# Score tiles taken from the widest to the narrowest, and the attention gate moved to GpSimd, in an eight-batch transformer layer on one core

## The chip, the core and the metric

The kernel runs on one core of a Trainium2 chip. TensorE (PE in the profile) multiplies matrices and transposes; VectorE (DVE), ScalarE (ACT) and GpSimd (POOL) work element by element; SyncE (SP) issues the loads and stores. Each engine takes its own instructions in the order in which they are written, and they meet only at semaphores. The metric is the device time of one execution in microseconds; lower is better.

## What is computed

For each of 8 batches of 512 tokens with 512 features: a layer norm with a shift and a scale made from a condition vector, attention with compressed queries and keys (16 heads of 128, and 64 rotated dimensions beside them) under a causal mask, a gate, and the input added; then a second layer norm, a dense layer and 8 small experts of which each token takes two, a second gate, and an add.

```python
h = _layernorm(x) * (1 + ca) + sa
kv_c = x @ W_kvd + b_kvd;  q_c = x @ W_qd + b_qd          # inside attention, x is h
q = concat([queries_c, rope(queries_r)]);  k = concat([keys_c, rope(keys_r)])
scores = einsum('bhqd,bhkd->bhqk', q, k) * scale           # masked above the diagonal
probs = softmax(scores);  ctx = einsum('bhqk,bhkd->bhqd', probs, values)
x = x + ga * (ctx @ W_o + b_o)
h = _layernorm(x) * (1 + cb) + sb
gate = top two of softmax(h @ router_w.T + router_b), renormalised
result = h @ base_w.T + base_b + 2 * sum over experts of (gate * (h @ A)) @ B
x = x + gb * result
```

## The kernel before

Everything is written out by hand, engine by engine, with a counter for each semaphore. The 512 tokens of a batch are 4 row tiles of 128, numbered 0 to 3. Because of the causal mask, the scores of row tile i are (i + 1) x 128 columns wide: tile 0 has 128 columns, tile 3 has 512. A batch has 16 heads in 4 groups of 4; head j of a group is worked on while head j + 1's scores are made.

One score tile goes through a chain. TensorE makes the scores in a bank `sk[i]` (`score`, five matmuls). VectorE adds the mask, takes the row minimum and makes the bias (`score`, L1266 and L1269). ScalarE takes the exponential and sums it (L936). VectorE takes the reciprocal of the sum (`reciprocal`, L1277). GpSimd multiplies the tile by it (`normalise`, L1781). TensorE transposes it, one matmul for each 128 columns (`turn`, L418). ScalarE copies the rounded part to `pT` (L943) and VectorE the remainder (L1283), and the bank is free. When all four tiles of a head are turned, `context` (12 matmuls) multiplies by the values. Meanwhile `query` (9 matmuls) makes the query of a head two ahead; ScalarE and VectorE write its two parts to `qa` (L898, L1206), and the first `score` of that head waits for them.

`turn`, `context`, `query`, `project`, `spin`, `feature` and the like all write to a ring of four banks `mb`. `m_bank` hands them out in turn, and TensorE waits until the user four places earlier has been read out by VectorE (the semaphore `m_free`).

The first group of a batch (`first`) has nothing but heads to work on. The middle groups have the output projection of the group before (`project`, 12 matmuls for each row tile) and the rotated parts of the next group (`spin`) spread through them. The last group (`last`) has four projections in its first quarter, then the next batch's normed features (`feature`, transposes) and latents. Behind the last group comes the border between two batches: `spin`, the last four projections, the gate and the added tokens, the second layer norm (`residual_stats`, `rstd_of`, `normed`), the first two queries of the next batch, the features, head 0's scores, the experts (`expert`), the dense layer (`base`), and the output (`ffn_out`). Then the next first group begins with head 0's turns.

SyncE loads the weights and stacks the rotated parts of each head (`pack`: four copies from `rr` to `q2` and `kk`, of 128 and 256 KB). `score` of a head waits for its stack too. Each load waits for the readers of what it overwrites, in the order in which SyncE's loads are written.

Of the kernel before, what the change touches and what calls it, by code (L numbers as in the profile page):

```python
# [21 lines left out]
NT = S // P  # L22
# [71 lines left out]
RINGS = dict(m=4)  # L94

def build(nc, x, inputs, consts, b_o, wmod, w_qd, w_kvd, heads_w, w_qr, w_kr, base_wT, ffn_a, ffn_b,
          f_row, out):
    with ExitStack() as ctx:
# [106 lines left out]
        def scratch(name, shape):  # L205
# [15 lines left out]
                 "h_mod rot_sum rot_hi rot_lo ln_var ln_rstd ln_xn ln_step res_step res_sum mod_b "  # L221
# [6 lines left out]
         h_mod, rot_sum, rot_hi, rot_lo, ln_var, ln_rstd, ln_xn, ln_step, res_step, res_sum, mod_b,  # L228
# [68 lines left out]
        def _(pe):  # L297
# [97 lines left out]
            def score(j, i, after_y=False):  # L395

                if i == 0:
                    pe.wait_ge(m_free, pl.since(("q", j % 2)))
                    pe.wait_ge(pack_in[j % 2], 64 * (pl.at("s") // (2 * NT) + 1))
                q, w = slice(i * P, (i + 1) * P), (i + 1) * P  # L400
                if after_y:
                    pe.wait_ge(y_mul, pl.at("y", i + 1))
# [33 lines left out]
            def project(t):  # L436
# [10 lines left out]
                pl.done("project")  # L447
                if t == NT - 1:
# [70 lines left out]
            for i in range(NT):  # L519
                score(0, i)  # L520

            def group(n, first, last, more):
# [4 lines left out]
                turn(0, 0)  # L527
                turn(0, 1)
                if first:
                    turn(0, 2)  # L530
                    turn(0, 3)
                    query(h0 + 2)
                    for i in range(NT):
                        score(1, i, after_y=True)
                    spin(n + 1, QQ, 1)
                elif not last:
                    score(1, 0)
                    score(1, 1)
                    spin(n + 1, KK, 0)
                    turn(0, 2)  # L540
                    score(1, 2)
                    spin(n + 1, KK, 1)
                    turn(0, 3)
                    score(1, 3)
                    query(h0 + 2)
                    spin(n + 1, QQ, 0)
                else:
                    score(1, 0)
                    score(1, 1)
                    turn(0, 2)  # L550
                    score(1, 2)
                    turn(0, 3)
                    score(1, 3)
# [7 lines left out]
                turn(1, 0)  # L561
                turn(1, 1)
                score(2, 0)
# [3 lines left out]
                score(2, 1)  # L567
                if not first and not last:
                    spin(n + 1, QQ, 1)
                elif last and more:  # L570
                    feature(1)
                elif last:
                    project(0)
                turn(1, 2)
                score(2, 2)
                if last and more:
                    feature(2)
                turn(1, 3)
                score(2, 3)
# [11 lines left out]
                turn(2, 0)  # L591
                turn(2, 1)
                score(3, 0)
                score(3, 1)
                if last and not more:
                    project(2)
                turn(2, 2)
# [1380 lines left out]
```

## Time and profile before

| | us |
|---|---|
| median of three runs | 2100.14 (2096.25 to 2100.39) |
| the profiled execution | 2098.68 |
| its span, from the first to the last instruction | 2096.8 |
| TensorE busy | 2015.1 |
| VectorE busy | 1409.5 |
| ScalarE busy | 849.0 |
| GpSimd busy | 806.5 |
| mean granted clock of TensorE | 0.989 of 2.4 GHz |

The profiled execution is 1.5 us shorter than the median. TensorE's busy time counts a matmul from its start to its modelled end, and neighbours overlap: in a dense stretch matmuls of 512 columns start 0.23 us apart, though each is listed with 0.39 us. So idle time in its timeline is idle time, and busy time is an upper bound of its work. From the first group's query of one batch to that of the next the trace has 243.7 us.

### The profile page before, as it was taken

To read this page: it belongs to the slowest core of one execution; us is meant where nothing else is said; L and a number is where in the kernel's file an instruction comes from. 1 tells how busy PE (TensorE), PEld (TensorE's weight loads), DVE (VectorE), ACT (ScalarE), POOL (GpSimd) and SP (SyncE) were. 2 spreads that over 40 slices of the span, in tenths; PEclk is the share of its full clock that TensorE was granted. 3 is DMA by queue.
4 is the path that set the end of the run, shared out by engine and by line. 5 is a ranking of instruction groups with operands and counts; after the bars stand their busy time and mean duration, and the time that the engine had idled before them with its cause. 6 is when DMAs were issued, how large, how long until landed. Compare 5 with 4: busy or idle time off the path is not lost.

```text
span 2096.8 us, 31380 instructions
## 1 busy us (share of the span) xinstructions
PE 2015.1 (96%) x10860; PEld 1685.4 (80%) x10860; DVE 1409.5 (67%) x4077; ACT 849.0 (40%) x2155; POOL 806.5 (38%) x889
## 2 busy tenths in 40 slices
PE   5889999999999999999999999999999999999987
PEld 1448888888878888888878888788887888788876
DVE  4457667676776666776676767776667767766654
ACT  2325433354434444254433444244442544334431
POOL 2124434444244442444244442444434542444422
PEclk9999999999999999999999999999999999999998
DMA  8977553565554653575635654546635655456541
GB/s 323 370 260 190 160 150 130 162 154 155 164 176 118 185 150 126 153 179 146 171 124 150 161 155 153 177 131 172 162 130 149 166 154 165 136 150 156 153 142 58
DMA packets 111668, 344.06 MB, mean 164 GB/s; under 512 B 13954, under 2 KB 14114, under 8 KB 109464
## 3 DMA queue, kind: packets, MB, share of 16 engines
q1 hardware_dynamic: 108360, 330.95, 54.7%
q0 software_dynamic: 3152, 11.10, 1.4%
q8 instruction: 89, 1.46, 0.3%
q14 instruction: 67, 0.55, 0.1%
HBM read 211.90 MB, written 29.43 MB: 115 GB/s over the span
## 4 chain that ended last, share of the span: by engine, by line
PE 82%; DVE 10%; ACT 4%; DMA 2%; issue 1%; POOL 0%; SPq 0%; POOLq 0%; DVEq 0%
PE mb L312 17%; PE mb L314 16%; PE mb L313 16%; PE mb L418 6%; PE sk L312 5%; PE sk L314 5%; PE sk L313 5%; PE sk L407 3%; PE sk L406 3%; DVE pT L1283 1%; DMA acc<-in_wmod 1%; PE mb L484 1%; ACT pr L936 1%; DVE sk L1266 1%; ACT mb L905 1%; DVE acc L1333 1%
## 5 line engine op out<-in xcount | busy, mean ns | idle before, releaser
L1781 POOL TENSOR_TENSOR pr<-pr,rsm 128x128 f32<-128x128 f32 (+3 forms) x512 | 368.6, 720 | 872.2 <-DVE rsm L1277 865.7
L936 ACT ACTIVATE pr<-sk,nb 128x128 f32<-128x128 f32 (+3 forms) x512 | 270.2, 528 | 419.2 <-DVE nb L1269 418.6
L1283 DVE TENSOR_TENSOR pT<-mb,pT 128x128 fp32r<-128x128 f32 (+3 forms) x512 | 236.1, 483 | 52.3 <-ACT pT L943 48.6
L1266 DVE CUSTOM_DVE_ANT_0 sk<-sk,cst 128x128 f32<-128x128 f32 (+3 forms) x512 | 248.6, 486 | 2.9 <-PE sk L407 2.9
L943 ACT ACTIVATE pT<-mb 128x128 fp32r<-128x128 f32 (+3 forms) x512 | 203.3, 437 | 96.6 <-PE mb L418 87.9
L418 PE MATMUL mb<-cst,pr 128*128 128x128 f32 x1280 | 202.6, 276 | 8.4 <-POOL pr L1781 6.6
L312 PE MATMUL sk<-kvT,qa 128*128 128x128 f32 (+3 forms) x512 | 190.3, 372 | 9.9 <-DVE hT L1204 6.4
L1206 DVE SCALAR_TENSOR_TENSOR qa<-mb,qbias,qa 128x512 fp32r<-128x512 f32 x128 | 95.0, 746 | 129.9 <-ACT qa L898 129.9
L418 PEld LDWEIGHTS mb<-cst,pr 128*128 128x128 f32 x1280 | 149.0, 141 | 28.0 <-DVE pT L1283 7.3
L312 PE MATMUL mb<-pT,kvr 128*128 128x512 f32 (+3 forms) x512 | 160.8, 314 | 10.1 <-DVE pT L1283 10.1
L314 PE MATMUL mb<-pT,kvr 128*128 128x512 f32 (+3 forms) x512 | 165.8, 324 | 0.0
L314 PE MATMUL sk<-kvT,qa 128*128 128x128 f32 (+3 forms) x512 | 165.7, 324 | 0.0
L313 PE MATMUL mb<-pT,kvr 128*128 128x512 f32 (+3 forms) x512 | 165.5, 323 | 0.0
L407 PE MATMUL sk<-kk,q 128*128 128x128 f32 (+3 forms) x512 | 165.4, 323 | 0.0
L313 PE MATMUL sk<-kvT,qa 128*128 128x128 f32 (+3 forms) x512 | 165.0, 322 | 0.0
L406 PE MATMUL sk<-kk,q 128*128 128x128 f32 (+3 forms) x512 | 164.6, 322 | 0.0
L898 ACT ACTIVATE qa<-mb,qbias 128x512 fp32r<-128x512 f32 x128 | 87.8, 686 | 166.2 <-PE mb L314 165.8
L312 PE MATMUL mb<-qcT,wp 128*128 128x512 f32 x384 | 154.7, 403 | 0.0
L1269 DVE TENSOR_SCALAR nb<-nmx,cb 128x1 f32<-128x1 f32 x512 | 139.9, 273 | 18.5
L314 PE MATMUL mb<-qcT,wp 128*128 128x512 f32 x384 | 152.2, 396 | 0.0
L313 PE MATMUL mb<-qcT,wp 128*128 128x512 f32 x384 | 152.0, 396 | 0.0
L1776 POOL TENSOR_TENSOR rr<-rr 128x512 fp32r<-128x512 f32 x108 | 140.7, 1323 | 28.7 <-ACT rr L931 28.7
(215 smaller groups left out, 4900.6 us busy)
## 6 DMA issues: line engine op xcount, KB each, us to landing
kk<-rr SPq DMA_DIRECT2D x256, 256.0 KB, 4.7
wvo<-wvo_d SPq DMA_DIRECT2D x32, 2048.0 KB, 8.1
wp<-wp_d SPq DMA_DIRECT2D x129, 384.0 KB, 4.5
q<-rr SPq DMA_DIRECT2D x256, 128.0 KB, 3.9
wr<-wr_d SPq DMA_DIRECT2D x33, 768.0 KB, 5.8
xn<-in_x SPq DMA_DIRECT2D x16, 1024.0 KB, 9.2
pT<-base_d SPq DMA_DIRECT2D x8, 2048.0 KB, 7.8
rr<-in_heads_w SPq DMA_DIRECT2D x16, 576.5 KB, 7.1
```

Of the source, the lines that this page charges most:

```text
L312: nc.tensor.matmul(o, a[HI], b[HI], start=first, stop=False, skip_group_check=True)
L313: nc.tensor.matmul(o, a[HI], b[LO], start=False, stop=False, skip_group_check=True)
L314: return nc.tensor.matmul(o, a[LO], b[HI], start=False, stop=last, skip_group_check=True)
L406: nc.tensor.matmul(ps, q2[:, j % 2, q], kk[:, j % 2, HI, 0:w], start=False, stop=False, skip_group_check=True)
L407: nc.tensor.matmul(ps, q2[:, j % 2, q], kk[:, j % 2, LO, 0:w], start=False, stop=True, skip_group_check=True).then_inc(s_full, 1)
L418: mm = nc.tensor.transpose(ps[:, k * P:(k + 1) * P], pr[:, j % 2, o + k * P:o + (k + 1) * P], idf)
L936: nc.scalar.activation(pr[:, j % 2, o:o + w], sk[i][:, 0:w], ACT.Exp, bias=nb[:, j % 2, i:i + 1], scale=-1.0, accum_out=sm[:, j % 2, i:i + ...
L943: nc.scalar.activation(pTv[:, HI, 0:i + 1, i * P:(i + 1) * P], mb[pl.slot("m")][:, 0:w].rearrange("p (k n) -> p k n", n=P), ACT.Copy).then ...
L1266: nc.vector.tensor_tensor_reduce(ps, ps, maskt[:, S - w:S], -SCALE, 3.0e38, ALU.add, ALU.min, nmx[:, j % 2, i:i + 1]).then_inc(s_min, 1)
L1283: nc.vector.tensor_tensor(pTv[:, LO, at[0], at[1]], mb[pl.slot("m")][:, 0:w].rearrange("p (k n) -> p k n", n=P), pTv[:, HI, at[0], at[1]], ...
L1776: nc.gpsimd.tensor_tensor(dst[LO], tmp[:, kind, half, :], dst[HI], ALU.subtract).then_inc(rot_lo, 1)
L1781: nc.gpsimd.tensor_tensor(pr[:, j % 2, o:o + w], pr[:, j % 2, o:o + w], rsm[:, j % 2, i:i + 1].broadcast_to([P, w]), ALU.mult).then_inc(p_ ...
```

## The change

In all attention code the row tiles are taken in the order 3, 2, 1, 0 (the tuple `TILES`), so the widest tile of a head is scored, reduced, exponentiated, normalised and turned first. The turns are now in two pairs instead of one pair and two single ones. In the first group, ScalarE's copy of the query (`query(h0 + 3)`, `query(h0 + 4)`) stands behind the last exponential of the head. The output and the dense layer are made in the same falling order. `gated` and the add of the tokens (`residual`) move: in the last group GpSimd multiplies the projections collected so far by the gate and adds the tokens, and at the border VectorE gates only the new projection, in its bank, and adds the sum (`gated_project`). SyncE issues the two stacks of the next batch's first heads ahead of the experts' weights.

```diff
+TILES = tuple(reversed(range(NT)))
...
-                if i == 0:
+                if i == TILES[0]:
                     pe.wait_ge(m_free, pl.since(("q", j % 2)))
                     pe.wait_ge(pack_in[j % 2], 64 * (pl.at("s") // (2 * NT) + 1))
...
-                turn(0, 0)
-                turn(0, 1)
+                turn(0, 3)
+                turn(0, 2)
                 if first:
-                    turn(0, 2)
-                    turn(0, 3)
+                    turn(0, 1)
+                    turn(0, 0)
                     query(h0 + 2)
...
-                for t in range(NT):
-                    if t % 2 == 0:
-                        pe.wait_ge(m_free, pl.at("m", t // 2 - 1))
+                pe.wait_ge(m_free, pl.at("m"))
+                for t in TILES:
...
+                if more:
+                    pack(NH * (b + 1))
+                    pack(NH * (b + 1) + 1)
                 sp.wait_ge(m_full, told["project", n0 + NG - 1])
                 sp.dma_start(cxT[:, 0:2 * NF].bitcast(F32), ff_d.rearrange("p k n -> p (k n)")).then_inc(ff_in, 16)
                 if more:
-                    pack(NH * (b + 1))
-                    pack(NH * (b + 1) + 1)
                     wvo_load(n0 + NG)
...
-            def gated(t):
+            def gated_project(t):

                 if t == 0:
                     dve.wait_ge(gab_in, pl.at("batch") * 16 + 16)
+                ps = mb[pl.slot("m")][:, :]
+                dve.wait_ge(m_full, pl.at("m", 1))
+                nc.vector.tensor_tensor(ps, ps, gab[:, 0, :], ALU.mult).then_inc(res_step, 1)
+                dve.wait_ge(res_step, pl.at("res", 1))
+                dve.wait_ge(res_sum, pl.at("res", 1))
+                nc.vector.tensor_tensor(acc[:, t, :], ps, acc[:, t, :], ALU.add).then_inc(m_free, 1)
+                pl.done("project", "summed")
...
+            def gated(n, t):
+
+                if t == 0:
+                    pool.wait_ge(gab_in, (n // NG + 1) * 16)
+                pool.wait_ge(m_free, told["project", n - 1, t])
+                nc.gpsimd.tensor_tensor(acc[:, t, :], acc[:, t, :], gab[:, 0, :], ALU.mult).then_inc(res_mul, 1)
...
+                gated(n0 + NG - 1, 2)
+                gated(n0 + NG - 1, 3)
+                for t in range(NT):
+                    residual(n0 + NG - 1, t, pl.at("batch") * 32 + (48 if more else 32))
```

How instructions stand on ScalarE in the second head of a first group, before: `pT<-mb` are the copies of the turns, `pr,sm<-sk,nb` the exponentials with their width last, `rr<-rr` the rounded rotated parts, `qa<-mb,qbias` the query of the head that is scored next.

```order
L943 ACTIVATE pT<-mb 128x2x128
L936 ACTIVATE pr,sm<-sk,nb 128x128
L943 ACTIVATE pT<-mb 128x3x128
L936 ACTIVATE pr,sm<-sk,nb 128x256
L943 ACTIVATE pT<-mb 128x4x128
L931 ACTIVATE rr<-rr 128x512 x2
L898 ACTIVATE qa<-mb,qbias 128x512
L936 ACTIVATE pr,sm<-sk,nb 128x384
L931 ACTIVATE rr<-rr 128x512 x2
L936 ACTIVATE pr,sm<-sk,nb 128x512
```

And after the change, from the same place (the second turn) to the same place (the query):

```order
L945 ACTIVATE pT<-mb 128x3x128
L938 ACTIVATE pr,sm<-sk,nb 128x512
L945 ACTIVATE pT<-mb 128x2x128
L945 ACTIVATE pT<-mb 128x128
L933 ACTIVATE rr<-rr 128x512 x2
L938 ACTIVATE pr,sm<-sk,nb 128x384
L938 ACTIVATE pr,sm<-sk,nb 128x256
L933 ACTIVATE rr<-rr 128x512 x2
L938 ACTIVATE pr,sm<-sk,nb 128x128
L900 ACTIVATE qa<-mb,qbias 128x512
```

The query's copy moves from the seventh place to the last: behind all four exponentials and both pairs of rotated parts.

VectorE at the border, the first row tile, before: `acc<-mb,acc` collects a projection, `acc<-acc,gab` gates it, `kvr<-mb` copies values of the next batch.

```order
L1300 TENSOR_TENSOR acc<-mb,acc 128x512
L1333 TENSOR_TENSOR acc<-acc,gab 128x512
L1222 CAST kvr<-mb 128x512
L1300 TENSOR_TENSOR acc<-mb,acc 128x512
L1333 TENSOR_TENSOR acc<-acc,gab 128x512
L1339 BN_STATS stats<-acc 128x6
```

After:

```order
L1332 TENSOR_TENSOR mb<-mb,gab 128x512
L1335 TENSOR_TENSOR acc<-mb,acc 128x512
L1341 BN_STATS stats<-acc 128x6
L1195 COPY tiny<-tiny 128x1
L1343 BN_AGGR mv<-stats 128x2
L1344 TENSOR_SCALAR ve<-mv 128x1
```

The gate now works on the bank, the add follows it, and the statistics follow at once.

SyncE at the border, before: `pT<-base_d` and `cxT<-ff_d` are the dense layer's and the experts' weights, `q<-rr` and `kk<-rr` the stacks of the next heads.

```order
L865 DMA pT<-base_d 128x4096
L752 DMA wr<-wr_d 128x1536
L869 DMA cxT<-ff_d 128x2112
L792 DMA q<-rr 64x1x512
L793 DMA kk<-rr 64x1x1024
L792 DMA q<-rr 64x1x512
```

After:

```order
L793 DMA q<-rr 64x1x512
L794 DMA kk<-rr 64x1x1024
L793 DMA q<-rr 64x1x512
L794 DMA kk<-rr 64x1x1024
L873 DMA cxT<-ff_d 128x2112
L749 DMA wvo<-wvo_d 128x4x1024
```

These are the last four of the eight copies of two stacks; all eight now stand ahead of `cxT<-ff_d`, and before they stood behind it.

## Rows read from the trace of the kernel before

**Rows 1.** The page: busy time by engine, and the shares of the chain that ended last.

```profile
PE 2015.1 (96%) x10860; PEld 1685.4 (80%) x10860; DVE 1409.5 (67%) x4077; ACT 849.0 (40%) x2155; POOL 806.5 (38%) x889
...
PE 82%; DVE 10%; ACT 4%; DMA 2%; issue 1%; POOL 0%; SPq 0%; POOLq 0%; DVEq 0%
```

**Rows 2.** Timeline of TensorE, first group of a batch: start us, us, instruction [idle before].

```profile
886.34 1.25 PE L418 MATMUL mb<-cst,pr 128*128 128x128 f32 x10
887.57 0.47 PE L312 MATMUL mb<-qcT,wp 128*128 128x512 f32 x1
...
896.90 0.51 PE L418 MATMUL mb<-cst,pr 128*128 128x128 f32 x3
...
905.18 0.52 PE L418 MATMUL mb<-cst,pr 128*128 128x128 f32 x3
...
908.56 0.63 PE L418 MATMUL mb<-cst,pr 128*128 128x128 f32 x4 [0.51 <-POOL pr L1781]
...
913.07 0.47 PE L312 MATMUL mb<-pT,kvr 128*128 128x512 f32 x1 [0.62 <-DVE pT L1283]
```

**Rows 3.** Timeline of TensorE, last group of that batch and the border behind it.

```profile
1054.17 0.55 PE L418 MATMUL mb<-cst,pr 128*128 128x128 f32 x3 [0.16 <-DVE hT L1204]
...
1073.37 0.47 PE L312 MATMUL mb<-pT,kvr 128*128 128x512 f32 x1 [0.41 <-DVE pT L1283]
...
1101.89 0.30 PE L312 MATMUL sk<-kvT,qa 128*128 128x128 f32 x1 [1.18 <-DVE hT L1204]
...
1105.56 0.23 PE L312 MATMUL mb<-cxT,hT 128*128 128x136 f32 x1
```

**Rows 4.** ScalarE's groups by form: shapes xcount | busy us, mean ns | idle before.

```profile
L936 ACT ACTIVATION_READ_ACCUMULATOR pr<-sk,nb 128x1 f32 x512 | 99.5, 194 | 0.0
...
L898 ACT ACTIVATE qa<-mb,qbias 128x512 fp32r<-128x512 f32 x128 | 87.8, 686 | 166.2 <-PE mb L314 165.8
L943 ACT ACTIVATE pT<-mb 128x512 fp32r<-128x512 f32 x128 | 76.2, 596 | 9.8 <-PE mb L418 8.7
L936 ACT ACTIVATE pr<-sk,nb 128x384 f32<-128x384 f32 x128 | 74.4, 581 | 120.7 <-DVE nb L1269 120.5
L931 ACT ACTIVATE rr<-rr 128x512 fp32r<-128x512 f32 x128 | 73.8, 631 | 50.5 <-POOL rr L1770 49.2 <-DMA kk<-rr 0.9 <-PE sk L509 0.3
...
L936 ACT ACTIVATE pr<-sk,nb 128x128 f32<-128x128 f32 x128 | 47.0, 367 | 146.1 <-DVE nb L1269 145.6
```

**Rows 5.** VectorE's groups by form.

```profile
L1269 DVE TENSOR_SCALAR nb<-nmx,cb 128x1 f32<-128x1 f32 x512 | 139.9, 273 | 18.5
...
L1206 DVE SCALAR_TENSOR_TENSOR qa<-mb,qbias,qa 128x512 fp32r<-128x512 f32 x128 | 95.0, 746 | 129.9 <-ACT qa L898 129.9
...
L1283 DVE TENSOR_TENSOR pT<-mb,pT 128x512 fp32r<-128x512 f32 x128 | 87.4, 683 | 11.5 <-ACT pT L943 11.5
...
L1266 DVE CUSTOM_DVE_ANT_0 sk<-sk,cst 128x256 f32<-128x256 f32 x128 | 54.1, 423 | 0.0
...
L1333 DVE TENSOR_TENSOR acc<-acc,gab 128x512 f32<-128x512 f32 x32 | 33.0, 1030 | 1.7
```

**Rows 6.** GpSimd's add of the tokens, by form.

```profile
L1795 POOL TENSOR_TENSOR acc<-acc,xn 128x512 f32<-128x512 f32 x32 | 41.3, 1291 | 29.4 <-DVE acc L1333 29.4
```

**Rows 7.** Timeline of SyncE at the border: the experts' load, the first head's last stack.

```profile
1091.67 0.32 SPq L869 DMA_DIRECT2D cxT<-ff_d  x1
...
1093.96 1.37 SPq L793 DMA_DIRECT2D kk<-rr  x1
```

**Rows 8.** Waits of TensorE: us in total, times, longest us.

```profile
PE mb L320 <- DVE xn L1347: 6.0, 1, 6.0
```

**Rows 9.** Timeline of TensorE at the start, the first score.

```profile
146.95 0.30 PE L312 MATMUL sk<-kvT,qa 128*128 128x128 f32 x1 [1.93 <-DMA kk<-rr]
```

**Rows 10.** Windows: us, busy by engine, granted clock (share of 2.4 GHz), DMA.

```profile
147.00:151.00 4.00, 4.00 (x19) 3.71 (x20) 2.34 (x11) 1.25 (x5) 1.34 (x3) 0.68 0.90 228
890.00:930.00 40.00, 38.87 (x234) 34.42 (x234) 31.34 (x105) 22.97 (x65) 17.88 (x23) 1.00 0.66 162
```

More of the change, by code:

```diff
@@ L518, in _ @@
             pe.wait_ge(bias_ev, 1)
-            for i in range(NT):
+            for i in TILES:
                 score(0, i)
@@ L566, in group @@
                     feature(0)
[L567 to L571, printed above, removed]
                 elif last:
                     project(0)
-                turn(1, 2)
+                elif not first:
+                    spin(n + 1, QQ, 1)
                 score(2, 2)
                 if last and more:
+                    feature(1)
+                turn(1, 1)
+                turn(1, 0)
+                score(2, 1)
+                if last and more:
                     feature(2)
-                turn(1, 3)
-                score(2, 3)
+                score(2, 0)
                 if not first and not last:
@@ L1043, in group @@
                 context(n, 0)
+                turn(3)
+                turn(2)
                 if first:
+                    score(2, 3)
+                    turn(1)
                     turn(0)
+                    spun(n + 1, KK)
+                    score(2, 2)
+                    score(2, 1)
+                    spun(n + 1, QQ)
+                    score(2, 0)
+                    query(h0 + 3)
+                elif not last:
+                    pl.done("spin")
+                    score(2, 3)
@@ L1048, in group @@
                     turn(1)
+                    turn(0)
+                    spun(n + 1, KK)
+                    score(2, 2)
+                    score(2, 1)
                     score(2, 0)
-                    turn(2)
+                    pl.done("project")
+                    query(h0 + 3)
+                elif more:
+                    feature(0, 0)
+                    score(2, 3)
+                    feature(1, 0)
+                    turn(1)
+                    turn(0)
+                    score(2, 2)
+                    feature(2, 0)
@@ L1598, in group @@
                     turn(0)
[L1599 removed]
+                    reciprocal(2, 2)
+                    score(2, 1)
                     score(2, 0)
[L1601 to L1603 removed]
+                    reciprocal(2, 1)
+                    query(h0 + 3)
                     reciprocal(2, 0)
[L1605 to L1610 removed]
@@ L1627, in group @@
-                    if last and more:
-                        feature(3)
-                    elif last:
-                        project(1, n % NG == 1)
-                context(n, 1)
+                    project(1, fresh)
+                context(n, 1)
+                turn(3)
+                turn(2)
+                score(3, 3)
+                score(3, 2)
+                reciprocal(3, 3)
+                if last and not more:
+                    project(2, fresh)
+                turn(1)
```

511 lines of the change are left out of this document (235 added, 276 removed).

## The prediction

> **What bounds the kernel now.** I began with the page's busy shares and its chain. TensorE is busy for 2015.1 us of a span of 2096.8, and the chain of what ended last lies 82% on TensorE, 10% on VectorE, 4% on ScalarE and none on GpSimd [rows 1]. So the kernel is bound by TensorE's instructions and by the few places where TensorE waits. The change takes no matmul away and adds none, so only waits of TensorE, and its clock, can move the time. I therefore read TensorE's timeline through one whole batch and looked for idle time in brackets. In the middle groups there is none. The first group has 0.51 and 0.62 us, with about 0.3 more lost in refilling behind them: 1.45 in all [rows 2]. The last group has 0.16 and 0.41; the border has 1.18 and smaller ones [rows 3]. The 1.18 is put down to `hT`, but it lies in front of head 0's score, which also waits for its stack: that stack is issued at 1093.96, 2.3 us behind the experts' load at 1091.67 [rows 7], and lands just ahead of the score. So a batch of 243.7 us holds only some 4 us of waits, and the kernel before can be made shorter by no more than about 1.5%. How much can be added by a worse order is open upward. That is why most of what follows is on what becomes late.
>
> **First group (8 times).** Here TensorE has nothing but heads, and a head's step takes 905.18 - 896.90 = 8.28 us [rows 2]. For each head, the query must be copied by ScalarE (0.686) and then by VectorE (0.746) before the next head's first score [rows 4, 5]. Before, ScalarE's copy stands seventh in the head, ahead of the exponentials of 384 and 512; now it is last. I lay the chain out from the start of the head's first turn. TensorE makes the scores of the widest tile first, and VectorE hands over its bias 3.6 us after that start (an estimate, counted along the scores and VectorE's copies of the head before). Then ScalarE and VectorE alternate: exponential of 512 with its sum 0.69 + 0.19 (an estimate: 384 took 0.58 and 128 took 0.37, so 0.11 for each 128 more [rows 4]), two copies `pT` of 3 and 1 blocks 0.66 together, two `rr` 1.26, exponential of 384 0.58, bias for 256 (row minimum 0.42, bias 0.27) [rows 5], exponential of 256 0.47 by the same steps, two more `rr` 1.26, exponential of 128 0.37, then `qa` 0.69 and VectorE's `qa` 0.75 [rows 4, 5]. With the accumulator reads that stand between the exponentials (0.19 each), less what overlaps on the two engines, I get 7.1 us, so the query is ready at 3.6 + 7.1 = 10.7. TensorE wants it at 8.28 + 0.76 (the two turns ahead of the score) = 9.04. It waits 1.7 us. From one query to the next the same chain is 9.95 long against 8.3, so a second wait of 1.65 comes at the next head; the third does not come, since the group ends. Against the 1.45 that go, the group is 1.9 longer: 8 x 1.9 = +15.2 us. Both ends: if VectorE and ScalarE keep up after all, the 1.45 go and nothing comes (-1.45); if nothing overlaps, two waits of 2.5 come (+3.6). I take +1.9 because the chain's durations are rows and only the overlap is mine.
>
> **The query behind the four first turns (7 times).** The query takes the bank that the first turn filled. Before, that is the narrow tile, read out early, and the query begins 1.23 us after the turns begin [rows 2]. Now the first turn is the four-block one, of 512 columns. From 886.34 on: four blocks 0.63 [rows 2], ScalarE's copy 0.60 [rows 4], VectorE's 0.68 [rows 5], and three hand-overs, 0.2: 888.44 against 887.57, so +0.87, x 7 = +6.1. The bounds are 0 (another user is late too) and +1.2.
>
> **Last group (7 times).** The four projections are collected by VectorE, and the query behind the second quarter takes the bank of feature 1. I have that bank free 6.65 us after the first turn, TensorE arrives at 5.6: +1.1, and +0.1 at feature 2. The 0.16 (0.31 with refilling) goes [rows 3]. Net +0.9 x 7 = +6.3, with bounds of -0.25 and +1.3.
>
> **Border (7 times).** This is the part that gains. VectorE's gate worked on memory for 1.03 us [rows 5]; now it works on the bank, for which I take the 0.69 of the like-sized read of a bank (`pT<-mb,pT`, 0.683 [rows 5]), and it falls to one tile after another. GpSimd's add of 1.29 [rows 6] no longer stands between two steps of VectorE. The two stacks are issued some 4 us earlier, since the rotated remainders come ahead of the adds and the experts' load behind the stacks, so the 1.18 goes [rows 3, 7]. What is left is 0.55 at feature 2 (the bank of the next batch's query) and 0.2 at the experts: -1.7 x 7 = -11.9. The experts' load comes later by the stacks' eight issues. I estimate that it lands near 1100. TensorE uses it first at 1105.56 [rows 3], and some 1.7 earlier after the change, 1103.8, so 3 to 4 us of cover are left; if they went, each microsecond beyond would cost 7. Bounds: -2.4 and 0.
>
> GpSimd's 32 multiplications, 32 x 1.29 = 41 us by the row of its add [rows 6], I cost at nothing: it is busy for 38% [rows 1], and they stand in the last group, where no exponential waits for it at that place. The Trainium skill, in "GPSIMD Engine Reference", section "4. When to use GPSIMD", says that elementwise work on two inputs is about twice as slow there as on VectorE. Rows 5 and 6 agree, 1.29 beside 0.69. If the multiplications came onto the path, the difference of 0.6 would give 32 x 0.6 = +19 us.
>
> **Middle groups, start and end.** My count of the middle groups in the new order leaves 0.9 to 1.3 us of slack in front of each wait, and 0.0 is what I take (bounds 0 and +0.3 in each of 16). The start has waits of its own for turns, -1.2. The end of the last batch has one wait of 6.0 us for `xn` [rows 8] and smaller ones; the shorter steps of gate and add take 1.9 off it, the stack-free end 1.8 more: -3.7.
>
> **Sum.** +15.2 + 6.1 + 6.3 - 11.9 - 1.2 - 3.7 = +10.8. From the profiled execution's 2098.7 that is 2109.5; that execution is 1.4 us below the median of the runs shown (2100.1), so I say 2110.
>
> **Rivals.** *The waits do not appear; faster.* One mechanism: in the first group VectorE's and ScalarE's chains overlap more than I allow, so that the query's copy is done before 9.04. It decides at 1.7 us of 7.1. Then 8 x -1.45 = -11.6, the query's bank costs 0 to +6.1, the last group is at its low end of -1.8, and the border and both ends keep -16.8. That is 2098.7 - 30.2 = 2069 without the bank's cost and 2075 with it; with the border at half it is near 2081, with half of the waits back 2089. For it: ScalarE is only 40% busy over the whole. Against: in the first group ScalarE is busy 22.97 of 40 us and VectorE 31.34 of 40 [rows 10], the latter alone nearly 80%, and they alternate.
>
> *The waits cost the clock; slower still.* At the start TensorE waits 1.93 us for a stack [rows 9], and in the 4 us behind it the granted clock is 0.68, between its two levels of 1.2 and 2.4 GHz; a first group with its 0.51 and 0.62 shows 1.00 over 40 us [rows 10]. "TensorE: Matmul & The Clock Gate", Part 1, of the Trainium skill says that the engine runs at half rate by default, that activity frees it and that idleness brings it back. Rows 9 and 10 agree as far as they go. My waits of 1.7 us are nearly as long as the one at the start, but they come after steady work, unlike it. The dip at the start costs (1 - 0.68) x 4 = 1.3 us. If 4 to 8 of the 16 waits of first groups bring one, it is +5 to +10, thus 2115 to 2120.
>
> *No net change.* About half of the waits come: +15.2 and +6.1 and +6.3 become some 0 to +16, against -16.8: 2098 to 2100.
>
> *The experts' load is late at the border.* The stacks' wait of 1.18 goes, but the load uses up its cover of 3 to 4 us and comes 1 us too late: +7 on top of the forecast, 2117. It is the smallest of the cases, and I count it with the clock's.
>
> **How the numbers follow.** The forecast (2104 to 2116) has 0.42, the clock or the late load 0.16, no net change 0.18, faster 0.24. A difference of 0.2% (4.2 us) is about what can be told from none. Faster: 0.24, same: 0.18, slower: 0.42 + 0.16 = 0.58. The range of 2088 to 2122 leaves out some 0.13 of the faster case and 0.05 of the clock's.
>
> **What would show it right or wrong.** In the changed kernel's timeline of TensorE: two waits of 1.6 to 1.7 us in each first group, before the first score of heads 3 and 4 of the batch, released by VectorE's `qa`; one of about 0.8 behind the first four turns; 1.1 at the last group's query; no wait before head 0's score at the border. The copies of turns and rotated parts on ScalarE then stand between the last bias and `qa`. A granted clock below 1.00 in a first group would show the second rival. The forecast is wrong if the waits before the scores in first groups are below 0.8 us, if a middle group waits at all, or if the first instruction of the experts waits for its load.

## The result, and the profile after

The changed kernel takes 2112.5 us (median of 4 runs, 2111.0 to 2113.4), the kernel before 2100.3: the ratio is 1.0061, with a 95% interval of 1.0045 to 1.0077. That is 12.2 us slower; the forecast was 2110, from 2088 to 2122. The profiled execution took 2113.4 with a span of 2111.5, so 14.7 more than the span before. The difference between the two profiles is what can be accounted for; two executions of one kernel differ by some us as well (the four of the changed kernel by 2.4, the four before by 4.9).

The page of the changed kernel, busy times and shares of the chain, to be read beside [rows 1]:

```profile
PE 2019.9 (96%) x10860; PEld 1694.2 (80%) x10860; DVE 1405.6 (67%) x4077; ACT 842.0 (40%) x2155; POOL 835.5 (40%) x921
...
PE 82%; ACT 7%; DVE 6%; DMA 2%; issue 2%; POOL 0%; SPq 0%; POOLq 0%; ACTq 0%; DVEq 0%
```

TensorE still holds 82% of the chain. ScalarE has gone from 4% to 7% in it, and VectorE from 10% to 6%: the place of the new waits is already visible here, although ScalarE is busy for less time than before. GpSimd has 32 instructions more, is 29 us busier, and less than half a percent of the chain lies on it.

The waits of TensorE in the changed kernel (total us, times, longest us), the largest behind the setup:

```profile
PE sk L313 <- DVE qa L1204: 21.8, 16, 2.5
...
PE mb L313 <- DVE hT L1202: 11.2, 17, 0.9
PE mb L313 <- DVE pT L1281: 9.7, 15, 1.4
...
PE mb L321 <- DVE xn L1349: 4.6, 1, 4.6
```

The first line is the forecast's main term, a score that waits for `qa`: two in each first group of batches 1 to 7, one of 2.53 us in batch 0, and a small one (0.41) in the last batch's last group. The wait for `xn` was 6.0 and is 4.6 [rows 8].

TensorE's timeline in batch 3 of the changed kernel (start us, us, instruction, idle before):

```profile
891.33 1.25 PE L419 MATMUL mb<-cst,pr 128*128 128x128 f32 x10
893.44 0.47 PE L313 MATMUL mb<-qcT,wp 128*128 128x512 f32 x1 [0.85 <-DVE pT L1281]
...
902.76 0.95 PE L419 MATMUL mb<-cst,pr 128*128 128x128 f32 x7
...
913.47 0.50 PE L313 MATMUL sk<-kvT,qa 128*128 128x512 f32 x1 [1.50 <-DVE qa L1204]
...
923.49 0.50 PE L313 MATMUL sk<-kvT,qa 128*128 128x512 f32 x1 [1.19 <-DVE qa L1204]
...
1056.62 0.48 PE L313 MATMUL mb<-qcT,wp 128*128 128x512 f32 x1 [0.86 <-DVE hT L1202]
...
1107.59 0.66 PE L321 MATMUL mb<-cst,xn 128*128 128x128 f32 x4 [0.20 <-DVE qa L1204]
1108.00 0.48 PE L313 MATMUL sk<-kvT,qa 128*128 128x512 f32 x1
...
1111.66 0.28 PE L313 MATMUL mb<-cxT,hT 128*128 128x136 f32 x1
...
1113.27 0.33 PE L313 MATMUL mb<-cxT,hT 128*128 128x136 f32 x1 [0.43 <-DVE hT L1202]
```

From top to bottom: 0.85 at the query behind the four turns; 1.50 and 1.19 in front of the first scores of two heads; 0.86 at the last group's query; 0.20 at the border, and no idle time in front of head 0's first score, where the kernel before had 1.18 [rows 3]; at the bottom the experts' first matmul without a wait, and 0.43 a little behind it, for the last quarter of the features that they read. The 0.51 and 0.62 of [rows 2] are gone.

ScalarE in the head that ends in the 1.50, and VectorE's last step:

```profile
906.35 0.69 ACT L938 ACTIVATE pr<-sk,nb 128x512 f32<-128x512 f32 x1 [1.92 <-DVE nb L1267]
906.94 0.19 ACT L938 ACTIVATION_READ_ACCUMULATOR pr<-sk,nb 128x1 f32 x1
907.03 0.54 ACT L945 ACTIVATE pT<-mb 128x256 fp32r<-128x256 f32 x2
907.45 1.16 ACT L933 ACTIVATE rr<-rr 128x512 fp32r<-128x512 f32 x2
908.49 0.59 ACT L938 ACTIVATE pr<-sk,nb 128x384 f32<-128x384 f32 x1
...
910.10 0.48 ACT L938 ACTIVATE pr<-sk,nb 128x256 f32<-128x256 f32 x1 [0.93 <-DVE nb L1267]
...
910.57 1.14 ACT L933 ACTIVATE rr<-rr 128x512 fp32r<-128x512 f32 x2
911.61 0.35 ACT L938 ACTIVATE pr<-sk,nb 128x128 f32<-128x128 f32 x1
...
911.95 0.68 ACT L900 ACTIVATE qa<-mb,qbias 128x512 fp32r<-128x512 f32 x1
```

```profile
912.67 0.75 DVE L1204 SCALAR_TENSOR_TENSOR qa<-mb,qbias,qa 128x512 fp32r<-128x512 f32 x1 [1.80 <-ACT qa L900]
```

ScalarE is idle for 1.92 us until the widest tile's bias comes, and then works, with one break of 0.93 us, until the query's copy, the last in the row. VectorE waits 1.80 us for that copy. TensorE began this head's turns at 902.76, so the bias came 3.6 us behind it, and the query was ready at 912.67 + 0.75 = 913.42, 10.7 behind it.

Where the 14.7 us lie is told by the first matmul of chosen queries, the same work in both programs. The stretches, in us; the first batch stands apart:

| stretch of a batch | before | after | difference |
|---|---|---|---|
| first group (query h0 + 2 to the next group's), batch 0 | 42.66 | 45.96 | +3.30 |
| first group, batches 1 to 7 | 41.48 | 43.28 | +1.81 |
| two middle groups | 98.23 | 98.10 | -0.13 |
| last group to the next batch's first query, mean of 7 | 66.29 | 66.84 | +0.55 |
| from there to the next query h0 + 2, mean of 7 | 37.48 | 37.21 | -0.27 |
| start, to the first query h0 + 2 | 156.02 | 154.44 | -1.58 |
| end, from the last group's query | 95.62 | 94.95 | -0.67 |

Summed: 3.30 + 7 x 1.81 - 8 x 0.13 + 7 x 0.55 - 7 x 0.27 - 1.58 - 0.67 = 14.6, the span's difference but for rounding. Batch 0 has 1.5 more than the others. Its wait is 2.53 long, and the clock fell behind it:

```profile
177.14 0.72 PE L313 MATMUL sk<-kvT,qa 128*128 128x512 f32 x1 [2.53 <-DVE qa L1204]
```

```profile
177.00:181.00 4.00, 3.86 (x12) 3.35 (x13) 3.96 (x10) 0.65 (x2) 0.77 (x1) 0.57 0.28 50
181.00:2050.00 1869.00, 1829.01 (x10114) 1575.10 (x10112) 1290.81 (x3786) 779.33 (x2032) 784.12 (x858) 1.00 0.54 152
```

The granted clock (third number from the end) is 0.57 in those 4 us, nearly the lower of the two levels, and 1.00 over the next 1869 us, with fourteen waits of 1.2 to 1.5 us in it.

Not every row of the table is an effect of the change. The start takes 151.6 to 154.4 us in four kernels that have the same instructions there (the changed kernel and runs 1, 3 and 5 below), the end 92.6 to 95.4, and the first group of batch 0 45.4 to 48.3 in the changed kernel and runs 3 and 5. The stretches of batches 1 to 7 agree within 0.1 us from batch to batch in the changed kernel.

### The profile page after: what moved, and what is told of

Same layout as the page of the kernel before. It is cut to its first block, busy times and chain, and to the rows that moved or that the text cites. A ratio compares the mean times of both kernels' runs of the same rounds, so it can differ in the third digit from the quotient of the medians.

```text
span 2111.5 us, 31420 instructions
## 1 busy us (share of the span) xinstructions
PE 2019.9 (96%) x10860; PEld 1694.2 (80%) x10860; DVE 1405.6 (67%) x4077; ACT 842.0 (40%) x2155; POOL 835.5 (40%) x921
## 4 chain that ended last, share of the span: by engine, by line
PE 82%; ACT 7%; DVE 6%; DMA 2%; issue 2%; POOL 0%; SPq 0%; POOLq 0%; ACTq 0%; DVEq 0%
PE mb L313 18%; PE mb L314 17%; PE mb L315 17%; PE mb L419 5%; PE sk L314 5%; PE sk L315 5%; PE sk L313 5%; PE sk L408 3%; PE sk L407 3%; ACT pr L938 2%; ACT mb L907 1%; DVE pT L1281 1%; ACT hT L910 1%; DVE sk L1264 1%; DVE hT L1202 1%
## 5 line engine op out<-in xcount | busy, mean ns | idle before, releaser
L1786 POOL TENSOR_TENSOR pr<-pr,rsm 128x512 f32<-128x512 f32 (+3 forms) x512 | 367.6, 727 | 886.8 <-DVE rsm L1275 886.8
L938 ACT ACTIVATE pr<-sk,nb 128x512 f32<-128x512 f32 (+3 forms) x512 | 270.7, 529 | 402.5 <-DVE nb L1267 399.0
L1264 DVE CUSTOM_DVE_ANT_0 sk<-sk,cst 128x512 f32<-128x512 f32 (+3 forms) x512 | 248.7, 486 | 10.1 <-PE sk L408 10.1
L945 ACT ACTIVATE pT<-mb 128x512 fp32r<-128x512 f32 (+3 forms) x512 | 195.3, 438 | 130.8 <-PE mb L419 123.5
L1281 DVE TENSOR_TENSOR pT<-mb,pT 128x512 fp32r<-128x512 f32 (+3 forms) x512 | 225.4, 482 | 13.6 <-ACT pT L945 8.4
L313 PE MATMUL sk<-kvT,qa 128*128 128x512 f32 (+3 forms) x512 | 177.7, 347 | 24.5 <-DVE qa L1204 21.8
L419 PE MATMUL mb<-cst,pr 128*128 128x128 f32 x1280 | 184.9, 275 | 2.1 <-POOL pr L1786 1.7
L314 PE MATMUL sk<-kvT,qa 128*128 128x512 f32 (+3 forms) x512 | 166.2, 325 | 0.0
L315 PE MATMUL sk<-kvT,qa 128*128 128x512 f32 (+3 forms) x512 | 165.7, 324 | 0.0
L408 PE MATMUL sk<-kk,q 128*128 128x512 f32 (+3 forms) x512 | 165.4, 323 | 0.0
L407 PE MATMUL sk<-kk,q 128*128 128x512 f32 (+3 forms) x512 | 165.3, 323 | 0.0
L315 PE MATMUL mb<-qcT,wp 128*128 128x512 f32 x384 | 151.6, 395 | 0.0
```

What stands on the lines that cost most here:

```text
L313: nc.tensor.matmul(o, a[HI], b[HI], start=first, stop=False, skip_group_check=True)
L314: nc.tensor.matmul(o, a[HI], b[LO], start=False, stop=False, skip_group_check=True)
L315: return nc.tensor.matmul(o, a[LO], b[HI], start=False, stop=last, skip_group_check=True)
L407: nc.tensor.matmul(ps, q2[:, j % 2, q], kk[:, j % 2, HI, 0:w], start=False, stop=False, skip_group_check=True)
L408: nc.tensor.matmul(ps, q2[:, j % 2, q], kk[:, j % 2, LO, 0:w], start=False, stop=True, skip_group_check=True).then_inc(s_full, 1)
L419: mm = nc.tensor.transpose(ps[:, k * P:(k + 1) * P], pr[:, j % 2, o + k * P:o + (k + 1) * P], idf)
```

## The experiments

My theory was that the loss is ScalarE's late copy (two waits for each first group), with the query behind the turns of a wide tile and the last group's query beside it, and that the border's part is a gain of its own. The rivals were the widest tile's chain on VectorE, GpSimd's multiplications, and the clock.

**1. ScalarE's copy of the query earlier.** Base: the changed kernel.

```diff
 # ScalarE, first group; the same for query(h0 + 4), and VectorE's part ahead of the reciprocal of tile 1
                     spun(n + 1, KK)
                     score(2, 2)
+                    query(h0 + 3)
                     score(2, 1)
                     spun(n + 1, QQ)
                     score(2, 0)
-                    query(h0 + 3)
```

> The changed kernel, but in first groups ScalarE copies the query (h0 + 3, h0 + 4) ahead of the exponentials of the two narrow tiles, and VectorE its part ahead of the reciprocal of tile 1. If the late place of ScalarE's copy makes the two waits of each first group (1.50 and 1.19 us before the first score of a head), both go or fall under 0.3: a first group takes 40.6 us from query to query and not 43.28, batch 0 loses its 2.53 us wait and the slow clock behind it, together about -23 us: 2090. Rival: the widest tile's own chain on VectorE (mask, minimum, bias, remainder) is the bound, and the copy's place is not: the waits stay above 0.8 us or appear at the turns of the next head, released by GpSimd, and the time is 2105 to 2112.

Measured: 2097.1 us, ratio to the kernel before 0.9976 (0.9960 to 0.9991), so 15.4 us less than the changed kernel's median. Both waits for `qa` are gone from the first groups of batches 1 to 7, but a first group takes 41.64, not 40.6: another wait has appeared.

```profile
911.55 0.33 PE L419 MATMUL mb<-cst,pr 128*128 128x128 f32 x1 [1.13 <-DVE hT L1206]
```

It stands at a turn of the next head, where the rival had put one, but VectorE ends it and not GpSimd: the turn waits for the bank of the context before it. VectorE does two remainders of the rotated query (`rr`, 910.89 at their end) ahead of the context's remainder, which ends at 911.5. Batch 0's first group is still at 46.35, as there is a 2.38 us wait in it that VectorE's `pT` ends. That wait did not lower the clock:

```profile
156.00:2050.00 1894.00, 1857.06 (x10275) 1598.82 (x10275) 1315.02 (x3847) 791.98 (x2063) 798.74 (x873) 1.00 0.55 154
```

So the cause of the two waits is shown; what taking them away is worth was over-estimated by a third (23 us against 15.4).

**2. Rising turns for head 0 of a batch.** Base: the changed kernel; the same on ScalarE and VectorE.

```diff
-                turn(0, 3)
-                turn(0, 2)
+                turn(0, 0 if first else 3)
+                turn(0, 1 if first else 2)
                 if first:
-                    turn(0, 1)
-                    turn(0, 0)
+                    turn(0, 2)
+                    turn(0, 3)
                     query(h0 + 2)
```

> The changed kernel, but in first groups the four turns of head 0 run from the narrowest to the widest; everything else falls. If the 0.85 us wait at the query behind them is the bank of the first turn, read out late because that tile is four blocks wide, the wait goes: 7 or 8 x -0.85 = -6 to -7 us, 2106. Rival: VectorE is late for another reason at that place (it still multiplies the dense layer's output), so that the wait stays at the query or moves to the context: 2112.

Measured: 2105.6 us, ratio 1.0026 (1.0009 to 1.0043). The stretch behind the border is 36.34 and not 37.21, so 0.87 less in each of 7 batches; the first group stays at 43.28. The wait at the query is gone and has not moved elsewhere, so the bank of the first turn, which a wide tile holds longer, is its cause.

**3. The experts' load ahead of the stacks again.** Base: the changed kernel.

```diff
-                if more:
-                    pack(NH * (b + 1))
-                    pack(NH * (b + 1) + 1)
                 sp.wait_ge(m_full, told["project", n0 + NG - 1])
                 sp.dma_start(cxT[:, 0:2 * NF].bitcast(F32), ff_d...).then_inc(ff_in, 16)
                 if more:
+                    pack(NH * (b + 1))
+                    pack(NH * (b + 1) + 1)
                     wvo_load(n0 + NG)
```

> The changed kernel, but SyncE issues the experts' load ahead of the two stacks of the next batch, as before the change. If the order on SyncE removed the wait before head 0's score at the border, it comes back with 0.6 to 1.2 us in each of 7 borders: +4 to +8 us, 2117 to 2120. Rival: the earlier rotated remainders on GpSimd removed it, and the order on SyncE is worth nothing: no wait there, 2112.

Measured: 2126.3 us, ratio 1.0116 (1.0081 to 1.0151), 13.8 more than the changed kernel. The wait before head 0's first score is there in all 7 borders. Two of them, in TensorE's timeline:

```profile
868.16 0.77 PE L313 MATMUL sk<-kvT,qa 128*128 128x512 f32 x1 [3.22 <-issue]
...
1116.19 0.47 PE L313 MATMUL sk<-kvT,qa 128*128 128x512 f32 x1 [1.59 <-DVE hT L1201]
```

SyncE's timeline in front of the second shows the order at work:

```profile
1106.11 0.32 SPq L870 DMA_DIRECT2D cxT<-ff_d  x1
1106.53 0.54 SPq L793 DMA_DIRECT2D q<-rr  x1
```

In the changed kernel the first stack goes out at 1095.68 for a query of the next batch at 1101.67, 6.0 us ahead of it; here at 1106.53 for 1108.02, 1.5 ahead. The waits are 1.59 to 1.86 in six borders and 3.22 in one, more than the 1.2 that I expected. And behind four of the seven the clock fell:

```profile
868.00:872.00 4.00, 3.84 (x14) 3.28 (x15) 1.36 (x4) 0.57 (x1) 0.00 (x0) 0.60 1.01 327
1117.00:1121.00 4.00, 4.00 (x19) 3.70 (x17) 2.38 (x6) 2.29 (x5) 0.00 (x0) 0.58 1.01 310
1612.00:1616.00 4.00, 4.00 (x17) 3.59 (x16) 1.91 (x5) 1.80 (x4) 0.00 (x0) 0.59 1.02 314
1861.00:1865.00 4.00, 4.00 (x21) 3.90 (x18) 2.81 (x8) 2.02 (x4) 0.00 (x0) 0.57 0.99 325
```

At a granted clock of 0.6 for 4 us each costs (1 - 0.6) x 4 = 1.6 us. So a wait of 1.6 to 1.9 us sometimes brings the clock down (1.59 did, 1.75 did not), and one of 1.5 did in none of the 7 cases in the changed kernel.

**4. The border's part alone, in the kernel before.** Gate and tokens on GpSimd in the last group, `gated_project` on VectorE at the border, the stacks ahead of the experts' load; tiles in rising order. The edit is that part of the diff, and `range(NT)` where the diff has `TILES`.

> The kernel before with one part of the change: gate and tokens on GpSimd in the last group, VectorE's gated add on the bank at the border, the stacks ahead of the experts' load; tiles in rising order as before. If the border's gain is its own, the waits of 1.18 and 0.37 us go in 7 borders and some 1 to 2 us at the last batch's second layer norm: -10 to -14 us against the kernel before, 2086 to 2090. Rival: the gain needs the falling order, or the gate on GpSimd holds back the exponentials' tiles in the last group: within 3 us of the kernel before, 2097 to 2103.

Measured: 2085.5 us, ratio 0.9925 (0.9902 to 0.9948), 14.7 below the 2100.2 of the kernel before beside it. The stretch behind the next batch's first query is 36.04, 1.44 less than before and 10.1 us in seven borders; groups are as before (41.46 for the first of batches 1 to 7). The rest of the 13.5 us between the two spans lies at the start (2.0) and the end (1.3), where the one wait for `xn` is 1.3 shorter (5.95 to 4.63) and the remainder is no more than what these stretches vary by. The first group's waits are those of [rows 2]:

```profile
902.24 0.63 PE L418 MATMUL mb<-cst,pr 128*128 128x128 f32 x4 [0.51 <-POOL pr L1781]
906.75 0.47 PE L312 MATMUL mb<-pT,kvr 128*128 128x512 f32 x1 [0.63 <-DVE pT L1285]
```

So the gain of the border needs nothing of the falling order. By the medians the change is a gain of 15 and a loss of 27.

Part of that gain may have a cause that I had not seen. In the kernel before, VectorE's multiplication by the gate has both operands in memory, and its 1.03 us [rows 5] is a mean of two durations. Three rows of VectorE and one of GpSimd, from one border of the kernel before:

```profile
1083.38 1.44 DVE L1333 TENSOR_TENSOR acc<-acc,gab 128x512 f32<-128x512 f32 x1
...
1086.52 1.54 DVE L1333 TENSOR_TENSOR acc<-acc,gab 128x512 f32<-128x512 f32 x1
...
1090.36 0.69 DVE L1333 TENSOR_TENSOR acc<-acc,gab 128x512 f32<-128x512 f32 x1
```

```profile
1086.21 3.00 POOL L1776 TENSOR_TENSOR rr<-rr 128x512 fp32r<-128x512 f32 x2
```

It took 1.34 to 1.54 us in the 14 cases in which GpSimd worked on rotated parts at the same time, and 0.69 in the 18 others. On the bank it took 0.69 to 0.70 in all 32 cases of the changed kernel, though GpSimd worked on rotated parts beside 14 of them. No run changes this overlap alone.

**5. GpSimd multiplies by the gate twice.** Base: the changed kernel.

```diff
+                nc.gpsimd.tensor_tensor(spare[:, :], acc[:, t, :], gab[:, 0, :], ALU.mult).then_inc(spare_in, 1)
+                pool.wait_ge(spare_in, NT * (n // NG) + t + 1)
                 nc.gpsimd.tensor_tensor(acc[:, t, :], acc[:, t, :], gab[:, 0, :], ALU.mult).then_inc(res_mul, 1)
```

> The changed kernel, but GpSimd does each of its 32 multiplications by the gate twice, the first time into a spare tile that nothing reads. If GpSimd's multiplications lie beside other work (busy 40%), 41 us more of them cost nothing: 2111 to 2114, and the last group stays at 66.84 us from its query to the next batch's. Rival: they hold up the tiles' normalising in the last group or the rotated parts at the border: the last group and border grow by 1 to 5 us each time, 2120 to 2145.

Measured: 2110.6 us, ratio 1.0061 (1.0038 to 1.0084), the changed kernel's own ratio. GpSimd's groups in this run:

```profile
L1800 POOL TENSOR_TENSOR spare<-acc,gab 128x512 f32<-128x512 f32 x32 | 41.4, 1295 | 0.0
L1802 POOL TENSOR_TENSOR acc<-acc,gab 128x512 f32<-128x512 f32 x32 | 41.3, 1289 | 2.5
```

41 us more on GpSimd move neither the last group (66.84, as in the changed kernel) nor the border (37.2). Even twice the multiplications lie beside other work.

**6. Only SyncE's order, in the kernel before.** The edit is the reverse of run 3's.

> The kernel before with one edit: SyncE issues the two stacks ahead of the experts' load. In the kernel before the rotated remainders are ready at 1089.2, but the stacks go out at 1092.1, since the experts' load ahead of them waits for the last projection. If that order alone makes the wait of 1.18 us before head 0's score, it goes in 7 borders: -6 to -8 us against the kernel before, 2092 to 2094. Rival: the wait is VectorE's features or the remainders themselves: no change, 2100.

Measured: 2094.3 us (median of 10) beside 2096.4 on the same chip, ratio 0.9987 (0.9977 to 0.9997). In the profile the wait before head 0's score (0.70 to 1.26 us in the seven borders of the kernel before) is gone from every border, and the stretch behind the next batch's first query is 36.6 for 37.48, 0.9 x 7 = 6 us. The timed runs show 2 us, with 0.6 to 4.8 within the interval. The direction is shown and the size is not: the profiled execution was the fastest of the ten (2089.3). The two slowest (2095.9 and 2097.4) have a mean granted clock of 0.985, the two fastest 0.988 and 0.989, and 0.003 of 2090 us is 6 us, so the clock can account for much of it. The experts' load may have a part in it too: it landed only 0.04 to 0.66 us ahead of its first use in the seven borders of the profile, and the other nine executions have no trace.

**7. Falling order, mended.** Runs 1 and 2 together, VectorE's remainders of the rotated query behind the context's, and in the last group:

```diff
 # ScalarE, last group
                     feature(0, 0)
+                    feature(1, 0)
                     score(2, 3)
-                    feature(1, 0)
```

> The changed kernel with four edits that keep the falling order of scores: ScalarE's early query copy, rising turns of head 0 in first groups, in the first group VectorE's remainders of the rotated query behind the context's remainder, and in the last group ScalarE's feature 1 ahead of the widest exponential. If each wait has the cause that the runs so far name: a first group 40.4 to 40.7 us (41.64 with the early copy alone), last group to the next query 66.0 (66.84), border 36.3: a batch 241 us, in all 2078 to 2084. Rival: falling order loads VectorE at the end of each head so that waits move instead of going: a batch stays above 242.5, 2092 or more.

Measured: 2100.9 us, ratio 1.0017 (1.0005 to 1.0028). The first group fell to 41.0 to 41.3 in batches 1 to 7. The last group rose to 67.8 and, in every second batch, to 69.4:

```profile
809.65 0.47 PE L313 MATMUL mb<-qcT,wp 128*128 128x512 f32 x1 [1.81 <-DVE hT L1206]
```

```profile
810.50:814.50 4.00, 4.00 (x14) 3.23 (x13) 2.35 (x8) 2.70 (x7) 1.12 (x2) 0.57 0.12 25
```

My fourth edit made the wait that it should remove longer (0.86 to 1.81). ScalarE now does feature 1 ahead of the widest exponential, so that comes later, and VectorE, whose order I had left alone, waits for it before it frees feature 1's bank:

```profile
807.91 0.17 DVE L1279 RECIPROCAL rsm<-sm 128x1 f32<-128x1 f32 x1 [1.29 <-ACT pr L938]
...
808.82 0.68 DVE L1206 TENSOR_TENSOR hT<-mb,hT 128x512 fp32r<-128x512 f32 x1
```

It is done at 809.50, and the query starts at 809.65. Behind that wait the clock fell in four batches of seven.

**8. Rising order, mended.** Run 4 with edits of the same kind: in first groups VectorE takes the minimum of tile 3 ahead of the query's remainder, ScalarE two exponentials earlier and the third turn ahead of the second exponential; in the last group feature 3 ahead of the widest exponential, and `turn(3, 3)` ahead of `latent(2)`.

```diff
 # ScalarE, first group, head 2
                     spun(n + 1, KK)
-                    query(h0 + 3)
                     score(2, 2)
-                    spun(n + 1, QQ)
+                    query(h0 + 3)
                     score(2, 3)
+                    spun(n + 1, QQ)
```

> The kernel before with the border's part of the change (as in the run with that alone) and edits in rising order: in first groups VectorE takes the widest tile's minimum ahead of the query's remainder, ScalarE takes two exponentials earlier and the third turn ahead of the second exponential; in the last group feature 3 ahead of the widest exponential, and the last turn ahead of latent 2. If the waits of 0.51, 0.62, 0.16 and 0.41 us are orders on VectorE and ScalarE, a first group falls from 41.46 to 40.1 to 40.6 and the last from 66.3 to 65.6: 2085.5 - 8 x 1.1 - 7 x 0.7 = 2072, range 2070 to 2077. Rival: the waits are the length of the chains themselves: they return one head later, 2083 to 2086.

Measured: 2076.2 us, ratio 0.9894 (0.9871 to 0.9917). The last group is 65.11 (66.29 before), better than expected. The first group is 41.16, hardly less than 41.47: two waits are left, at the last turn and at the context.

```profile
903.55 0.66 PE L418 MATMUL mb<-cst,pr 128*128 128x128 f32 x4 [0.56 <-DVE hT L1208]
907.71 0.47 PE L312 MATMUL mb<-pT,kvr 128*128 128x512 f32 x1 [0.24 <-DVE pT L1287]
```

**9. Run 8 with VectorE's remainders behind the context's.**

> The mended rising kernel, with one more edit: in first groups VectorE's remainders of the rotated query stand behind the context's remainder. The 0.56 us wait at the last turn of head 2 is then named right (the bank of the context, freed late because two remainders stand ahead of it on VectorE): it goes, and the first group falls from 41.16 to 40.4 to 40.8: 2070 to 2074. Rival: VectorE only does the same work in another order, and the wait moves to the context of that head: 41.1, 2076.

Measured: 2074.5 us, ratio 0.9881 (0.9864 to 0.9897), the lowest median of all, though the interval overlaps that of run 8. But the first group is 40.95 for 41.16: the 0.56 went from the turn and came back at the context. The rival had this right.

```profile
901.33 0.47 PE L312 MATMUL mb<-pT,kvr 128*128 128x512 f32 x1 [0.80 <-DVE pT L1287]
```

**10. Run 7 without its fourth edit.**

> The mended falling kernel without its fourth edit (feature 1 stands behind the widest exponential again on ScalarE). If that edit alone made the last group longer (67.8 to 69.4 for 66.84) and brought the slow clock in every second batch, the last group returns to 66.84 and the clock stays full from the first batch's start to the last batch's end: a batch 242.4, in all 2087 to 2092. Rival: the slow stretches belong to the other three edits: they stay, 2096 or more.

Measured: 2088.0 us, ratio 0.9939 (0.9923 to 0.9956), on the same chip as run 9. The last group is back at 66.84, a batch takes 242.4 behind the first, and no slow stretch is left from 156 to 2025 us. So both the 1.81 us wait and the slow clock of run 7 belonged to the edit on feature 1.

## Why the prediction was right, and where it was off

**First group.** Right in place, cause and nearly in size: +1.9 for each was forecast, +1.81 measured in seven batches. The chain came out as worked out: bias 3.6 us behind the turns, query ready 10.7 behind them. The waits are 1.50 and 1.19 where I had 1.7 and 1.65: the second was over-sized by 0.46. The two make 2.69 and the group grew by 1.81, so the old waits gave back 0.9 and not the 1.45 that I took off. The two errors partly cancel in the net. Run 1 removes both waits by moving the copy alone. For batch 0 I had no term of its own: its wait is 2.53, and the clock adds its share; +3.3 for +1.9.

**The query behind the turns.** +0.87 was forecast, a wait of 0.85 came, and run 2 took 0.87 away.

**Last group.** Place and releaser are as forecast, 0.86 for 1.1. The stretch is 0.55 longer, for +0.9: the wait was over-sized. That the bank of feature 1 is its cause is read from the traces of the changed kernel and of run 7, where freeing it later made the wait longer; no run took the wait away.

**Border.** The wait before head 0's score is gone, and runs 3 and 6 show that SyncE's order made it; -1.7 was forecast. Run 4 gives the border's part alone -1.44 in rising order, and in the changed kernel the stretch behind the border is 37.21 - 0.87 = 36.34 without the turns' wait, so -1.14. The term that failed is what there was to gain. I had -1.7 with 0.75 of waits left, so about 2.45 to begin with; TensorE's idle time in this stretch of the kernel before is 1.4 on average, and the wait that I read as 1.18 is 0.70 to 1.26 in the seven borders, 1.0 on average. What is left of waits is 0.20 and 0.43 where I had 0.55 and 0.2. The gate on the bank took 0.70 as forecast, but the 1.03 that I set against it is the mean of 0.69 and 1.34 to 1.54: the step is shorter for two row tiles of each border and not for all four.

**The experts' load.** It was not late, but its cover was mis-sized: I had 3 to 4 us. In the changed kernel it is issued behind all eight stacks, and the second row gives its KB and the us from issue to landing:

```profile
1103.07 0.59 SPq L873 DMA_DIRECT2D cxT<-ff_d  x1
```

```profile
cxT<-ff_d SPq DMA_DIRECT2D x1, 1056.0 KB, 7.2
```

It lands 7.2 us later, at 1110.2, 1.4 ahead of its first use at 1111.66. Over the seven borders the cover is 1.0 to 2.4 us, for 7.1 to 7.2 before; in run 4 it is down to 0.04 in one border. The change spent nearly all of it, and a border that is shortened further would meet this load.

**Start and end.** -1.2 was forecast for the start, and -1.58 came, but kernels with the same start differ by 2.8 us, so neither is shown. For the end -3.7 was forecast and the two profiles give -0.67. Most of what is missing is not the change. From the last group's query to the first transpose of `xn`, in the changed kernel and in run 3, which has the same instructions there:

```profile
2016.55:2072.00 55.45, 47.16 (x234) 39.55 (x233) 34.01 (x98) 15.42 (x44) 21.41 (x24) 0.94 0.36 119
```

```profile
2033.04:2086.10 53.06, 44.77 (x234) 37.59 (x233) 34.02 (x98) 15.41 (x44) 21.39 (x24) 1.00 0.39 124
```

The stretch takes 53.1 at a granted clock of 1.00 and 55.5 at 0.94. With the end of the kernel before it takes 57.4 at 0.95 (kernel before) and 56.1 at 0.99 (run 6). At like clocks the change thus takes some 2 to 3 us off it, of which the wait for `xn` gives 1.33 and not the 1.9 that I took. Behind it the same 136 matmuls take 39.5 us for 38.2; that is not the change either, as run 5 takes 38.3 with the same instructions. I had no term for what the clock does at the end.

**The rivals.** The clock's rival gave its price a little low (1.3 us a case; 1.6 in run 3), and its condition did not hold in the changed kernel: waits of 1.2 to 1.5 us kept the full clock in seven batches, and only batch 0's 2.53 lost it. Part 1 of "TensorE: Matmul & The Clock Gate" in the Trainium skill says that idleness brings the lower rate back; runs 3 and 7 agree where it came, with a granted clock of 0.57 to 0.60 behind waits of 1.59 to 3.22 us; behind six others of 1.62 to 1.81 us it stayed at 1.00. The late load did not happen. That GpSimd's multiplications cost nothing was weighed against "GPSIMD Engine Reference", section "4. When to use GPSIMD", in the Trainium skill, which sends such work to VectorE: each took 1.29 us on GpSimd against 0.69 for the same multiplication on VectorE where it ran undisturbed. Run 5 shows that they still cost nothing here.

**The sum.** It was +10.8 us; the profile has +14.7, the medians +12.2, within the forecast's own range. The 3.9 us between sum and profile are +3.9 of the border, +3.0 of the end and +0.8 of first groups, less 2.4 of last groups, 1.0 of middle groups and 0.4 of the start. So the main term and the signs of the large terms were right by their mechanism, while the closeness of the total owes something to errors that took each other away, and to start and end, which vary by 2 to 3 us by themselves.

## What to carry to other kernels

A change made of independent parts is best predicted, and tried, part by part: here one part was worth -15 us by itself and was hidden by a reordering that cost +27. When a tile order is turned over, look at the last instruction of each round on the engine that hands TensorE its next operand: the change put the longest wait at the head of ScalarE's queue and the copy that TensorE needs first at its end. The falling order itself need not cost that: with three orders mended it took 2088.0 us (run 10), though the mended rising order stayed ahead (2074.5, run 9). A load that waits for a late event should stand behind those that could go already, as long as its own cover lasts; and a wait that goes on one bank or queue tends to come back one step later, as in runs 1 and 9, so count the whole round and not the wait.

## What the hardware showed that I had not expected

The length of a wait does not decide by itself whether the clock falls. In the changed kernel 14 waits of 1.50 and 1.19 us brought no fall; of 7 waits of 1.59 to 3.22 in run 3 four did, and of 7 equal waits of 1.81 in run 7 four, in every second batch. Batch 0's wait of 2.53 in the changed kernel was followed by one, and waits of 2.38 and 2.45 in batch 0 of runs 1 and 8 were not. A fall costs about 1.6 us (the last group of run 7 takes 69.4 with it and 67.8 without), so such a wait is nearly doubled. A wait of 1.8 us and one of 1.2 are thus not 0.6 apart, and an edit that makes a wait a little longer can cost much more than the difference.

VectorE's multiplication of two operands in memory took 1.34 to 1.54 us in the 14 cases with one of GpSimd's 128x512 operations on rotated parts beside it, and 0.69 in the 18 others; with one operand in the bank it took 0.70 either way. So where the mean duration of a group of instructions seems long, its instructions should be read one by one.
